# Reordering the block loop of a state-space layer with a quantized feed-forward layer: one software pipeline over four engines

## What was changed

The functions of each engine are cut into smaller ones and called in another order. The scan stands at the head of a block; the first product of b-1 stands ahead of the input product of b+1; GeLU 0 and 1 come before the two squares and two square roots, and GeLU 2 to 7 after them; `mm2` is split by its 32 contraction tiles instead of by output columns, and its semaphore `m2h` counts halves, so that each half of `k2` waits only for the half of `mm2` that read it. The evacuation of `u` (`ve_uev`) moves behind the large reduction. The second norm has its own sums (`sm2`, `sq2u`). The scaling of the quantization of x2, formerly an ACT pass (`vta`), is fused in two VectorE instructions. The order of the uses of `pT` follows.

```diff
@@ ScalarE @@
-            se_fa(0)
+            se_sq1(0)
+            se_sqrt1(0)
+            se_xnfm(0)
             for b in range(NIT + 2):
+                oi1 = b - NCH - 1
+                has1 = 0 <= oi1 < NCH
+                if NCH <= b < NIT:
+                    se_hb(b)
+                if has1:
+                    se_k1fm(oi1)
+                    se_gelu(oi1, 0)
+                    se_gelu(oi1, 1)
+                if NCH <= b < NIT:
+                    se_sq2(b)
                 if b + 1 < NIT:
-                    se_fa(b + 1)
-                if b < NIT:
-                    se_fb(b)
-                oi1 = b - NCH - 1
-                if 0 <= oi1 < NCH:
-                    se_back(oi1)
+                    se_sq1(b + 1)
+                if NCH <= b < NIT:
+                    se_sqrt2(b)
+                if b + 1 < NIT:
+                    se_sqrt1(b + 1)
+                if has1:
+                    for g in range(2, 8):
+                        se_gelu(oi1, g)
+                if b + 1 < NIT:
+                    se_xnfm(b + 1)
+                if has1:
+                    se_rowbc(oi1)
@@ VectorE @@
-                D_().then_inc(S["vtq"], 1)
-                v.wait_ge(S["vta"], oi + 1)
-                v.tensor_scalar(k1[:], scr_vt[:], TL["C_t"][:, 0:1],
-                                TL["nC_t"][:, 0:1], op0=ALU.add, op1=ALU.add); D_()
+                v.tensor_scalar(vs2[:, 0:1024], xn2[:], TL["sc1"][:, 0:1],
+                                TL["C_t"][:, 0:1], op0=ALU.mult, op1=ALU.add); D_()
                 if oi >= 1:
                     v.wait_ge(S["k1T"], oi)
-                v.tensor_single_scalar(k1s[oi % 2][:], k1[:], TL["a1t"][:, 0:1],
-                                       ALU.mult)
+                v.tensor_scalar(k1s[oi % 2][:], vs2[:, 0:1024],
+                                TL["nC_t"][:, 0:1], TL["a1t"][:, 0:1],
+                                op0=ALU.add, op1=ALU.mult)
                 D_().then_inc(S["k1s_"], 1)
...
                 D_().then_inc(S["hmax"], 1)
+                if b + 1 < NIT:
+                    ve_uev(b + 1)
                 v.wait_ge(S["hmaxT"], oi + 1)
...
                 v.wait_ge(S["bce"], oi + 1)
-                if oi >= 1:
-                    v.wait_ge(S["mm2"], oi)
                 for half in range(2):
+                    if oi >= 1:
+                        v.wait_ge(S["m2h"], 2 * oi - 1 + half)
...
             for b in range(NIT + 3):
                 oi1 = b - NCH - 1
                 oi3 = b - NCH - 3
+                if b < NIT:
+                    ve_scan(b)
                 if 0 <= oi3 < NCH:
                     ve_out(oi3)
+                if NCH <= b < NIT:
+                    ve_fb1a(b)
                 if b + 1 < NIT:
-                    ve_fa(b + 1)
-                if b < NIT:
-                    ve_fb(b)
+                    ve_fa1a(b + 1)
+                if NCH <= b < NIT:
+                    ve_fb1b(b)
+                if b + 1 < NIT:
+                    ve_fa1b(b + 1)
+                    ve_fa2(b + 1)
+                if NCH <= b < NIT:
+                    ve_fb2(b)
                 if 0 <= oi1 < NCH:
-                    ve_back_a(oi1)
+                    ve_back_a(oi1, b)
+                elif b + 1 < NIT:
+                    ve_uev(b + 1)
@@ TensorE @@
-                for hk in range(32):
-                    ti = t.matmul(
-                        pout[:, d * 512:(d + 1) * 512],
-                        k2[:, hk * 128:(hk + 1) * 128],
-                        t2T[:, hk * 1024 + d * 512:hk * 1024 + d * 512 + 512],
-                        start=(hk == 0), stop=(hk == 31))
-                if d == 1:
-                    ti.then_inc(S["mm2"], 1)
+                for hk in tiles:
+                    for d in range(2):
+                        ti = t.matmul(
+                            pout[:, d * 512:(d + 1) * 512],
+                            k2[:, hk * 128:(hk + 1) * 128],
+                            t2T[:, hk * 1024 + d * 512:hk * 1024 + d * 512 + 512],
+                            start=(hk == 0), stop=(hk == 31))
+                ti.then_inc(S["m2h"], 1)
...
             for b in range(NIT + 2):
+                oi1 = b - NCH - 1
+                oi2 = b - NCH - 2
+                has1 = 0 <= oi1 < NCH
+                has2 = 0 <= oi2 < NCH
+                if has1:
+                    te_k1sT(oi1)
+                if NCH <= b < NIT:
+                    te_wout(b)
+                if has1:
+                    te_mm1(oi1)
                 if b + 1 < NIT:
                     te_fa(b + 1)
-                if b < NIT:
-                    te_fb(b)
-                oi1 = b - NCH - 1
-                oi2 = b - NCH - 2
-                if 0 <= oi1 < NCH:
-                    te_B1(oi1)
-                if 0 <= oi2 < NCH:
-                    te_mm2(oi2, 0)
-                if 0 <= oi1 < NCH:
-                    te_Btr(oi1)
-                if 0 <= oi2 < NCH:
-                    te_mm2(oi2, 1)
+                if has2:
+                    te_mm2(oi2, range(0, 16))
+                if has1:
+                    te_btr(oi1, b)
+                if has2:
+                    te_mm2(oi2, range(16, 32))
```

More of the change, by code:

```diff
@@ L31 @@
         _PT_ORDER.append(("k", _oi1))
+    if _b + 1 < NIT:
+        _PT_ORDER.append(("x", _b + 1))
 PT_IDX = {key: i for i, key in enumerate(_PT_ORDER)}
@@ L230, in _, with se_hb, se_k1fm, se_gelu @@
             evac_ternary(NWT - 1)
-            def se_fa(it):
-                own = it >= NCH
-                oi = it - NCH
+            def se_hb(it):
+                s.wait_ge(S["scan"], it + 1)
+                s.copy(hb_s[:], h_s[it % 2][:])
+                s.drain().then_inc(S["hb"], 1)
+            def se_k1fm(oi):
+                s.wait_ge(S["k1T"], oi + 1)
+                if oi >= 1:
+                    s.wait_ge(S["mm1"], 8 * oi)
+                s.copy(k1fm[oi % 2][:], pT[:])
+                s.drain().then_inc(S["k1fm_"], 1)
+                s.drain().then_inc(S["pTe"], 1)
+            def se_gelu(oi, g):
+                s.wait_ge(S["mm1"], 8 * oi + g + 1)
+                if g == 0 and oi >= 1:
+                    s.wait_ge(S["k2_"], oi)
+                bank = pm1a if g % 2 == 0 else pm1b
+                s.activation(h_sb[:, g * 512:(g + 1) * 512], bank[:], AF.Gelu,
+                             bias=0.0, scale=1.0)
+                s.drain().then_inc(S["gelu"], 1)
+            def se_sq2(it):
+                oi = it - NCH
+                s.wait_ge(S["x2_"], oi + 1)
+                if it >= NCH + 1:
+                    s.wait_ge(S["k1s_"], it - NCH)
+                s.activation(scr_sq[:], x2[oi % 3][:], AF.Square, bias=0.0,
+                             scale=1.0, accum_out=TL["sq2u"][:, 0:1])
+                s.drain().then_inc(S["sq2a"], 1)
+            def se_sq1(it):
                 s.wait_ge(S["lx"], 16 * (it + 1))
-                if own and oi >= 2:
-                    s.wait_ge(S["vtq"], oi - 1)
+                if it >= NCH + 2:
+                    s.wait_ge(S["k1s_"], it - 1 - NCH)
                 s.activation(scr_sq[:], xb[it % 2][:], AF.Square, bias=0.0,
@@ L240, in se_fa, with se_sqrt2, se_sqrt1, se_xnfm @@
                 s.drain().then_inc(S["sq1a"], 1)
+            def se_sqrt2(it):
+                oi = it - NCH
+                s.wait_ge(S["sqr2q"], oi + 1)
+                s.activation(TL["sqr2"][:], TL["vc2"][:], AF.Sqrt, bias=0.0,
+                             scale=1.0)
+                s.drain().then_inc(S["sqr2a"], 1)
+            def se_sqrt1(it):
                 s.wait_ge(S["sqr1q"], it + 1)
-                s.activation(TL["sqr"][:], TL["vc"][:], AF.Sqrt, bias=0.0, scale=1.0)
+                s.activation(TL["sqr"][:], TL["vc"][:], AF.Sqrt, bias=0.0,
+                             scale=1.0)
                 s.drain().then_inc(S["sqr1a"], 1)
+            def se_xnfm(it):
                 s.wait_ge(S["xnT"], it + 1)
@@ L249, in se_fa, with se_rowbc @@
                 s.drain().then_inc(S["pTe"], 1)
[L251 to L273, removed]
-                if oi >= 1:
[L275 to L286, removed]
+            def se_rowbc(oi):
                 s.wait_ge(S["rowT"], oi + 1)
@@ L417, in _, with ve_scan @@
                 D_().then_inc(S["q1"], 1)
-            def ve_fa(it):
+            def ve_scan(it):
+                if it == 0:
+                    ini = zero64[:, 0:1]
+                elif it == NCH:
+                    v.tensor_tensor(cgt[:], h_s[(it - 1) % 2][:, 127:128],
+                                    P64["gate64"][:], ALU.mult); D_()
+                    ini = cgt[:, 0:1]
+                else:
+                    ini = h_s[(it - 1) % 2][:, 127:128]
+                if it - NCH - 1 >= 1:
+                    v.wait_ge(S["hb"], it - NCH - 1)
+                v.tensor_tensor_scan(h_s[it % 2][:], abt[:], u_s[it % 2][:], ini,
+                                     op0=ALU.mult, op1=ALU.add)
```

(129 more changed lines are left out.)

35 lines of the change are left out of this document (20 added, 15 removed).

## The computation

```python
def step(h, u_t):                       # u = W_in . layernorm(x)
    h = h * Abar + u_t * Bbar
    return (h, h * C_param)
...
x = x + attn(layernorm(x))              # scan over 8192 tokens, then W_out
...
def quant_act(x):
    scale = 127.0 / clip(max(abs(x), axis=-1), EPS, None)
    return clip(round(x * scale), -128.0, 127.0) / scale
def quant_weight(w):
    s = clip(mean(abs(w)), EPS, None)
    return clip(round(w / s), -1.0, 1.0) * s
h = gelu(quant_act(layernorm(x)) @ quant_weight(w1).T)     # 1024 -> 4096
x = x + quant_act(h) @ quant_weight(w2).T                  # 4096 -> 1024
```

## Baseline

| what | value |
|---|---|
| measured time, median of 2 | 3192.35 us |
| profiled execution's own time | 3190.43 us |
| its span, slowest core | 3188.6 us |
| TensorE matmul busy | 1339.9 us, 42% |
| VectorE busy | 1250.8 us, 39% |
| ScalarE busy | 590.9 us, 19% |
| chain that ended last | PE 32%, DVE 32%, DMA 15%, ACT 9%, issue 8% |
| `mm2`, line 694 | 522.6 us in 2048 matmuls |
| `mm1`, line 668 | 299.2 + 258.1 us in 2 x 4096 |
| granted clock of TensorE, 0 to 1014 us / 1246 to 3188 us | 1.00 / 0.74 |

### Its profile

The page is one execution under the profiler, slowest core; times in us unless marked ns, Lnnn a source line. Parts: engine busy times, 40 slices in busy tenths (PEclk is TensorE's granted clock), DMA queues, the critical chain, the costliest instruction groups (busy, mean ns, idle before and its releaser), DMA issues.

```text
span 3188.6 us, 33792 instructions; the slowest of 8 cores (3182.6 to 3188.6 us)
## 1 busy us (share of the span) xinstructions
PE 1339.9 (42%) x12248; PEld 931.0 (29%) x12248; DVE 1250.8 (39%) x1963; ACT 590.9 (19%) x906; POOL 17.6 (1%) x37
## 2 busy tenths in 40 slices
PE   0001222111113445555445555554555555455566
PEld 0001111111112333433333343333334333333434
DVE  2334554323324343343444334344443434443343
ACT  0001222111112212211121221112122111122210
POOL 0000000000000000000000000000000000000000
PEclk9999999999999677777767677777677777676778
DMA  3444333111110000000000000000000000000000
GB/s 106 151 140 130 119 121 97 40 43 44 40 46 14 14 21 14 14 14 14 14 20 21 14 14 14 14 14 20 21 14 14 14 14 14 20 21 14 8 7 20
DMA packets 33896, 120.14 MB, mean 38 GB/s; under 512 B 4996, under 2 KB 4996, under 8 KB 33732
## 3 DMA queue, kind: packets, MB, share of 16 engines
q10 hardware_dynamic: 18432, 67.12, 6.6%
q1 hardware_dynamic: 10692, 34.08, 3.3%
q0 software_dynamic: 4608, 16.78, 1.3%
HBM read 101.19 MB, written 16.78 MB: 37 GB/s over the span
## 4 chain that ended last, share of the span: by engine, by line
PE 32%; DVE 32%; DMA 15%; ACT 9%; issue 8%; DVEq 3%; ACTq 1%; SPq 0%; POOL 0%; POOLq 0%
DMA vs<-w 11%; PE pout L694 9%; PE pm1a L668 9%; DVE hred L514 7%; PE pm1b L668 6%; DVE vs L537 5%; DMA xb<-xh 3%; DVE k L538 3%; DVE xn L423 2%; PE pmisc L628 2%; PE pT L618 2%; ACT xnfm L247 2%; DVE xn L437 2%; DVE vs L472 1%; DVE TLblk L492 1%
## 5 line engine op out<-in xcount | busy, mean ns | idle before, releaser
L694 PE MATMUL pout<-t2T,k 128*128 128x512 bf16 x2048 | 522.6, 420 | 9.5 <-DVEq L554 9.5
L514 DVE TENSOR_REDUCE hred<-h_sb 128x128 f32<-128x4096 f32 x32 | 228.0, 7126 | 550.5 <-ACTq L286 550.5
L668 PE MATMUL pm1a<-k1fm,t1T 128*128 128x128 bf16 x4096 | 299.2, 241 | 318.4 <-ACTq L277 308.7
L618 PE MATMUL pT<-identb,xn 128*128 128x128 bf16 x512 | 64.7, 306 | 756.6 <-DVEq L439 756.6
L668 PEld LDWEIGHTS pm1a<-k1fm,t1T 128*128 128x128 bf16 x4096 | 280.0, 109 | 329.8 <-issue 329.5
L694 PEld LDWEIGHTS pout<-t2T,k 128*128 128x128 bf16 x2048 | 213.8, 106 | 294.8 <-issue 106.2
L537 DVE TENSOR_TENSOR vs<-h_sb,sc2bc 128x2048 f32<-128x2048 f32 x64 | 146.7, 2292 | 344.9 <-PE pout L694 340.0
L618 PEld LDWEIGHTS pT<-identb,xn 128*128 128x128 bf16 x512 | 49.5, 137 | 778.0 <-issue 778.0
L668 PE MATMUL pm1b<-k1fm,t1T 128*128 128x128 bf16 x4096 | 258.1, 223 | 0.0
L668 PEld LDWEIGHTS pm1b<-k1fm,t1T 128*128 128x128 bf16 x4096 | 243.9, 100 | 0.0
L605 PE MATMUL pT<-identb,k 128*128 128x128 bf16 x512 | 64.7, 306 | 213.8 <-DVEq L417 213.8
(11 more groups left out here) (140 smaller groups left out, 1173.6 us busy)
## 6 DMA issues: line engine op xcount, KB each, us to landing
vs<-w ACTq DMA_DIRECT2D x128, 512.0 KB, 3.5
xb<-xh SPq DMA_DIRECT2D x32, 512.0 KB, 3.4
xb<-xo SPq DMA_DIRECT2D x32, 512.0 KB, 3.3
out<-out_s POOLq DMA_DIRECT2D x32, 512.0 KB, 2.9
xn<-win SPq DMA_DIRECT2D x1, 256.0 KB
h_sb<-wout SPq DMA_DIRECT2D x8, 32.0 KB, 1.8
P64blk<-logA SPq DMA_DIRECT2D x1, 0.2 KB
P64blk<-Bp SPq DMA_DIRECT2D x1, 0.2 KB
```

Source lines behind the costliest of these rows:

```text
L514: v.tensor_reduce(hred[:, 0:128], h3, AX.X, ALU.max, apply_absolute_value=True)
L618: ti = t.transpose(pT[:, f * 128:(f + 1) * 128], xn[:, f * 128:(f + 1) * 128], identb[:])
L668: ti = t.matmul(reg, t1T[:, k * 4096 + m * 128:k * 4096 + (m + 1) * 128], k1fm[oi % 2][:, k * 128:(k + 1) * 128], start=(k == 0), stop=(k ...
L694: ti = t.matmul(pout[:, d * 512:(d + 1) * 512], k2[:, hk * 128:(hk + 1) * 128], t2T[:, hk * 1024 + d * 512:hk * 1024 + d * 512 + 512], sta ...
```

## Forecast, written ahead of the run

No engine was full: engines took turns, the first product waiting behind a norm chain it mostly did not need. 3192 minus 630 (second pass) minus 107 (first pass) gave 2455 us, range 2395 to 2580.

## On the chip

| | before | after |
|---|---|---|
| measured, median | 3192.67 us | 2438.01 us |
| profiled execution's own time / span | 3190.43 / 3188.6 us | 2457.58 / 2456.0 us |
| mean granted clock, slowest core of the profile | 0.82 | 0.939 |
| TensorE / VectorE / ScalarE busy | 1339.9 / 1250.8 / 590.9 us | 1264.8 / 1260.8 / 557.0 us |

The account below looks back on a forecast made before the run.

Parts of the forecast that it names:

- The gap between second and first product goes from 32.2 to 6.5 us: Second-pass block, end of second product to first group of first product: 6.5 of 32.2 us stay, so minus 26.
- That gap was laid to the norm chain and half of `k2` as one term: Second-pass gap: VectorE's k2 and norm-scan-norm chain fill 32.2 us; half of k2, scan and two copies stay, 6.5 us.
- Plus 4 us for two squares, two roots and a second table switch between GeLU 1 and 2: Second-pass block: these now sit on the path and hold both banks of the first product, plus 4 us.
- Plus 2 us, since the first half of the second product ends behind the reduction: Second-pass block: that half ends some 2 us after the 7.13 us reduction instead of before it, plus 2 us.
- The clock starts at 0.50 after the gap, as now: TensorE in the second pass: granted clock still starts at 0.50 after the gap, as in the kernel before.
- The sum, minus 20 of 68.85: Second-pass block: minus 26, plus 4, plus 2 give minus 20 of 68.85 us; 32 times, minus 630 us.
- First pass minus 107 us: First pass: with the scan ahead of the next norm, the x load lands under it; minus 3.4 us, 32 times.
- The way to a slower kernel, products held at 0.50 throughout: Second pass: denser products held at 0.50 add some 28 us, block 77 us, kernel about 3345; chance of slower 0.02.

## Review

### Why the prediction was right

**The main cause of the measured time is that the products and the norms no longer take turns.** The kernel went from 3192.67 to 2438.01 us (0.7635, interval 0.7601 to 0.7669). With only the first product (with its copy and its GeLUs) put back behind the next block's norm and input product, the kernel took 2749.82 us and a second-pass block 57.30 us instead of 47.30. These 10.0 us are half of the 20.33 us that a block lost. With all three engines' lists in the old order, and the other parts of the change kept, it took 2936.27 us; the order is 498 of the 755 us, 111 of them in the first pass. The fused quantization and the split of the second product and `k2` gave 4.9 and 3.4 us of the 20.33, and the new order of scan and norms the other 2.0.

**How the old order bound.** In one block of the kernel before, the input of the first product, `k1s`, was ready at 1969.1 us, and the `k2` that had to be done before its GeLUs at 2013.35. TensorE transposed that input only at 2027.23, behind the next block's norm and input product:

```profile
1968.59 0.49 DVE L507 TENSOR_SCALAR k1s<-vs,TLblk 128x1024 bf16<-128x1024 bf16 x1
...
2027.23 1.03 PE L652 MATMUL pT<-identb,k1s 128*128 128x128 bf16 x8
```

The copy `k1fm`, for which the first product waits, reads transposes that TensorE had ended by 2028.3 us. It started at 2036.78, since ScalarE's list had its part of the second norm of another block ahead of it, last a pass of 1.15 us (2035.42 to 2036.57) that waited for VectorE. The Trainium skill, "PSUM — Partial Sum Buffer", section "Engine vs sequencer instructions", says that the queues of ScalarE and VectorE are strictly first in, first out. The trace agrees: the copy followed the pass in front of it after 0.21 us, with its data ready for 8 us.

**Point by point.**

- *The gap between second and first product goes from 32.2 to 6.5 us.* Right: 6.4 us in the kernel after (1815.71 to 1822.15).
- *That gap was laid to the norm chain and half of `k2` as one term.* The size was right, but the term holds parts that the prediction did not tell apart. The fused quantization alone, on the kernel before, took 67.63 us a block down to 62.72 (3039.78 us). The pass it removes is 1.15 us long, but it waited 4.19 us for VectorE in front of the copy. Splitting the second product and `k2` by halves took it to 59.31 us; scanning first and interleaving the two norms, in all three lists, to 57.30; the first product ahead of the norms to 47.30.
- *Plus 4 us for two squares, two roots and a second table switch between GeLU 1 and 2.* Measured plus 4.8: the first product took 16.5 us before (2038.06 to 2054.54) and 21.3 after (1822.15 to 1843.43). The prediction counted the pause (4.03 us) and not that the clock falls after it: the next group ran at 0.53, and from its start to that of the one behind it are 3.19 us instead of 1.79. With the group behind that the low clock cost 1.6 us, and the first two groups, 1.0 us quicker than before, hid most of it. With GeLU 0 and 1 behind the roots (2408.04 us) the pause only moves, and the first product takes 21.3 us again.
- *Plus 2 us, since the first half of the second product ends behind the reduction.* Measured 1.6: from the end of the first product to the transpose of the maxima 8.3 us before, 9.9 after.
- *The clock starts at 0.50 after the gap, as now.* This was the step that was off, and in the kernel's favour. The second half of the second product took 8.59 us in that block, beginning at 0.50, and takes 7.08 at 1.00: minus 1.5, and the small products ahead of it minus 0.2. Over the whole kernel its two halves took 522.6 us of matmul time before and 465.7 after, 1.8 us a block; the first product gave 1.2 us a block of that back (557.3 and 595.3 us). The two halves now lie 2.9 us apart instead of 4.4, since the first ends behind the reduction, which fits the higher clock. No run tests it alone, and it is not the whole: in four early blocks of the kernel after, the second half took 8.4 to 10.0 us with the halves 3.0 to 3.4 us apart.
- *The sum, minus 20 of 68.85.* The terms of one block, -25.8 + 4.8 + 1.6 - 1.7, make -21.1, and 68.85 became 47.7 us. Blocks with all stages at work fell by some 22 us, from 68.9 to 70.8 us to some 47.8. That the mean over 31 blocks is -20.3, so near to the forecast, is in part luck: the first and last blocks, in which not all stages work, had less to lose, and four blocks of the kernel after took 51.2 to 53.0 us at a lower clock. The forecast's 32 times 20 is 640 us and not 630; the slip is small beside its range.
- *First pass minus 107 us.* Right: 400.6 us before, 292.5 after. With the scan of the first pass alone behind the norm again, the kernel took 2545.92 us, 108 us more, a first-pass block 12.5 us instead of 9.1, and VectorE waited 3.67 us a block for the load of x.
- *The way to a slower kernel, products held at 0.50 throughout.* Did not occur: from 950 to 2200 us the granted clock was 0.91, against 0.74 in most of the second pass before.

**The clock is also the reason why parts do not add exactly.** With both halves of `k2` waiting for the whole second product, VectorE's delay is 3.65 us, and a block grew by 5.3 us in the mean, to 2613.58 us in all. Eight blocks in which the second half of the second product took 7.08 us came to 51.5 to 52.0 us, 3.7 to 4.2 above the 47.8 us of most blocks of the kernel after; those in which it took 8.4 to 10.0 us came to 54.2 to 57.3. In another block the first group of the first product was granted 0.50 and the second 0.63, where the kernel after has 0.60 and 1.00. With the first product late, the second half of the second product took 8.4 to 10.0 us instead of 7.08. So of the 10.0 us that the early first product gives, 1.3 to 2.9 are clock.

The Trainium skill, "TensorE: Matmul & The Clock Gate", Part 1, says that the array runs at half rate when it was idle and at full rate once busy, and puts the penalty of the ramp at under 1% of a typical kernel's span. The two rates agree with the traces (0.50 and 1.00, that is 1.2 and 2.4 GHz). The small penalty is that of one warm-up and does not carry over here: in one block of the kernel after the slow groups cost (1825.11 - 1822.15) + (1837.85 - 1834.66) - 2 x 1.78 = 2.6 us of 47.7, over 5%, since it is paid again after each pause. Here 1.78 us is the distance of two groups at full rate.

### What to carry to other kernels

When no engine is full and each waits for the next, look for the instruction whose data are long ready and ask what stands ahead of it in its own engine's list; here a 1.15 us pass cost 4.9 us a block in that way, and a late scan 3.4 us a block of load. Put work of another block that depends on nothing new at the head of each list, and let buffers come free in the halves in which they are read. A pause in TensorE's work can cost more than itself: here one of 4.0 us cost another 1.6 us, since the groups behind it ran below full clock.

### What the runs showed of the hardware that was not expected

- The clock falls after a short pause in dense work. In the kernel after, TensorE had run 5.36 us at 1.00, stood still for 4.03 us, and was granted 0.53 in the next 3.44 us. The 3.0 us with only small products ahead of the second half of the second product (1805.61 to 1808.63, 1.0 us busy) left it at 1.00 in that block.
- The same product in the same place took 7.08 or 8.41 us in two blocks that followed each other, with `k2` waiting for the whole product. In the kernel after, four blocks in a row took 51.2 to 53.0 us at a granted clock of 0.79 to 0.84, and later ones 47.8 at 0.93, with the same instructions in the same order. Times of single blocks differ by the clock, and means over many blocks are needed.
- A switch of ScalarE's function table cost little more than its load: in the kernel after, the root ended at 1832.46, the load took from 1832.60 to 1833.88, and the GeLU began at 1833.90, 1.44 us in all. The Trainium skill, "ScalarE: Activation LUTs", section "What ACT_TABLE_LOAD costs", gives 1283 ns for the load, and the trace agrees (1.28 us). It adds about 1380 ns of drain for each switch; this trace does not show them.
